# Layer-norm roots on GpSimd, block-transposed softmax sums and a 49-row cross stack in a decoder layer

**Trace summary.** How to read it: one execution, slowest core, us unless ns; L and a number is a source line. 1 busy time by engine, 2 the same in 40 slices (tenths; PEclk the granted TensorE clock), 3 DMA queues, 4 the chain that set the end, 5 groups by cost and what they waited for, 6 DMA issues and landing times.

```text
span 302.4 us, 4091 instructions; the slowest of 8 cores (295.2 to 302.4 us)
## 1 busy us (share of the span) xinstructions
PE 253.1 (84%) x1346; PEld 169.8 (56%) x1346; DVE 198.8 (66%) x618; ACT 126.8 (42%) x208; POOL 114.1 (38%) x81
## 2 busy tenths in 40 slices
PE   6199697698869889499968993989989879999993
PEld 5188484443646536265564442535348658989882
DVE  7977965348789899459725973755848995333136
ACT  1242324353322440236833660657997423343310
POOL 8500821606408642000660340046485542363033
PEclk9879687959999999779995998799999988999999
DMA  6970769405865108300095576723333442222003
GB/s 159 279 109 3 169 151 213 104 24 138 182 165 131 38 24 182 44 3 0 3 131 103 161 185 78 103 40 86 129 92 122 135 141 69 69 72 69 1 2 139
DMA packets 27429, 30.63 MB, mean 101 GB/s; under 512 B 4616, under 2 KB 16520, under 8 KB 27400
## 3 DMA queue, kind: packets, MB, share of 16 engines
q1 hardware_dynamic: 27408, 30.37, 43.0%
HBM read 24.23 MB, written 5.90 MB: 100 GB/s over the span
## 4 chain that ended last, share of the span: by engine, by line
PE 52%; DVE 17%; DMA 16%; ACT 6%; issue 5%; SPq 2%; POOL 0%; ACTq 0%; DVEq 0%
PE proj L959 9%; PE down L1141 9%; PE up L1125 7%; PE score L1067 6%; PE score L1070 5%; PE max L1036 4%; PE heads_ps L1092 3%; DMA recip<-inverse_rows 3%; DMA cross_q_stack<-cross_q_rows 3%; ACT probs L683 2%; DMA cross_q_stack<-cross_shift_rows 2%; DMA self_q_stack<-self_q_rows 2%; DVE recip L895 2%; PE sums_ps L1092 2%; DMA inverses<-sums 2%
## 5 line engine op out<-in xcount | busy, mean ns | idle before, releaser
L865 DVE CUSTOM_DVE_ANT_0 max<-max,mask_q 128x256 f32<-128x256 f32 x128 | 50.5, 452 | 12.9 <-issue 12.6
L683 ACT ACTIVATE probs<-score,padc_f 128x512 f32<-128x512 f32 x56 | 37.4, 689 | 33.8 <-PE score L1070 33.2
L1067 PE MATMUL score<-cross_q_stack,cross_k_stack 97*128 97x512 f32 x56 | 28.1, 516 | 14.6 <-DMA cross_q_stack<-cross_shift_rows 8.5
L1141 PE MATMUL down<-w1r,hid 128*128 128x512 f32 x128 | 34.7, 411 | 3.4 <-DVE hid L929 3.3
L1036 PE MATMUL max<-cross_k_blocks,q 128*128 128x512 f32 x64 | 35.3, 567 | 2.3 <-DVE cross_row_max L865 1.9
L929 DVE CAST hid<-h 128x256 fp32r<-128x256 f16 (+1 forms) x28 | 17.9, 650 | 26.2 <-ACT h L733 24.8
L1125 PE MATMUL up<-xf,w0r 128*128 128x256 f32 (+1 forms) x224 | 33.4, 299 | 0.1
L1125 PEld LDWEIGHTS up<-xf,w0r 128*128 128x128 f32 x224 | 30.9, 190 | 3.8 <-ACT xf L722 0.8
L568 POOL TENSOR_TENSOR w1r<-stage,w1r 128x1024 fp32r<-128x1024 f32 x8 | 19.1, 2392 | 32.7 <-ACT w1r L629 32.7
L608 POOL TENSOR_SCALAR cross_k_blocks<-cross_k,cross_block_mask 128x256 fp32r<-128x256 f32 x16 | 14.5, 925 | 38.6 <-PE max L1036 30.7
L1141 PEld LDWEIGHTS down<-w1r,hid 128*128 128x128 f32 x128 | 23.6, 195 | 9.1 <-DVE hid L929 2.6
(11 more groups left out here) (153 smaller groups left out, 445.4 us busy)
## 6 DMA issues: line engine op xcount, KB each, us to landing
stage<-in_w SPq DMA_DIRECT2D x16, 512.0 KB, 3.9
self_q_stack<-self_q_rows SPq DMA_DIRECT2D x12, 256.0 KB, 6.6
cross_q_stack<-cross_q_rows SPq DMA_DIRECT2D x12, 256.0 KB, 6.5
self_q_rows<-q SPq DMA_DIRECT2D x8, 256.0 KB, 3.2
cross_q_rows<-q SPq DMA_DIRECT2D x8, 256.0 KB, 3.1
x_keep<-in_x SPq DMA_DIRECT2D x4, 256.0 KB, 5.4
probs<-in_self_wq SPq DMA_DIRECT2D x2, 512.0 KB, 8.8
stage<-in_ctx_t SPq DMA_DIRECT2D x2, 512.0 KB, 8.6
```

What stands on the lines that cost most here:

```text
L683: act.activation(probs[:, place, u % 4, :], score_bank(A, m, u)[1][:, :], ACT.Exp, bias=pad, scale=A.scale).then_inc(A.exp_done, 1)
L865: mx = dve.tensor_tensor_reduce(one, one, mask_q[m][:, qt, :], 1.0, -FLOOR, ALU.add, ALU.max, A.row_max[:, qt, blk + j, c:c + 1])
L1067: mm = pe.matmul(out, A.k_stack[m][:, 0 if A.causal else g, kt * P:(kt + 1) * P], A.q_stack[m][:, qt, g * DC:(g + 1) * DC, :], start=True, ...
L1141: mm = pe.matmul(down_ps[t][:, :], hid[:, n % RING, t * P:(t + 1) * P], w1r[f // 4 % 3][h][:, f % 4, :], start=(f == 0 and h == 0), stop=( ...
```

**Old kernel.**

| | before |
|---|---|
| median of 3 runs | 305.58 us (303.86 to 307.19) |
| the profiled execution: span of the slowest core | 302.4 us (cores 295.2 to 302.4) |
| PE / DVE / ACT / POOL busy | 84% / 66% / 42% / 38% |
| granted TensorE clock, median by die | 0.926, 0.935 |
| chain that ended last | PE 52%, DVE 17%, DMA 16%, ACT 6%, issue 5% |

**Task.**

```python
def _layernorm(x, axis=-1, eps=1e-05):
    m = jnp.mean(x, axis=axis, keepdims=True)
    v = jnp.var(x, axis=axis, keepdims=True)
    return (x - m) / jnp.sqrt(v + eps)
...
scores = where(causal, q @ k.T / sqrt(32), min)          # self, one k and v for 16 heads
ctx = softmax(scores) @ v;  x = x + ctx @ out_w.T + out_b
...
scores = where(mask | padding, -inf, q @ k.T / 4)        # cross, 8 groups of 4 heads
out = softmax(scores) @ v;  x = x + out @ Wo.T + bo
...
D = gelu(x16 @ W0.T + bias0).astype(float16)             # x16: layernorm(x) in float16
x = x + (D @ W1.T + bias1).astype(float16)
```

**Patch.** Three parts. The Newton iteration for the inverse root on VectorE becomes an addition and a power on GpSimd. Softmax sums are transposed in 32 x 32 blocks, so that each stands in one column, and the reciprocal is taken of 16 (self) or 32 (cross) columns; in self attention the inverses are transposed back, in cross attention values are multiplied in the transposed form and then transposed back. That replaces in cross attention the copies by ScalarE, the DMA round trip of the sums (sequence 0) and the lane shuffle (sequence 1). The cross stack puts its shift in row 48 of 49, not in row 96 of 97 with zeros between, so the stacks need no clearing.

```diff
-SHIFT_ROW = 96
-STACK = 97
+        self.shift_row, self.stack = 3 * head_dim, 3 * head_dim + 1
...
 SYNC_ORDER: gather_sums, spill_inverses and spread_inverses C0.0-1 go
-split_low 3, bias_residual S0.0, split_low 4-5, bias_residual S0.1, split_low 6-8, bias_residual S1.0, query_mask 0, split_low 9,
-k_spread C0, clear_stack 0, bias_residual S1.1, clear_stack 1, query_mask 1, k_spread C1, split_low 10, normalise C0.0, head_low C0.0,
-split_low 11, bias_residual C0.0, normalise C0.1, bias_residual C0.1, head_low C0.1, split_low 12-15, bias_residual C1.0, split_low 16,
-bias_residual C1.1, split_low 17-27
+root S0, set_ones 0-1, split_low 3, bias_residual S0.0, root S1, split_low 4-5, bias_residual S0.1, split_low 6-8, bias_residual S1.0,
+query_mask 0, split_low 9, root C0, k_spread C0, bias_residual S1.1, query_mask 1, root C1, k_spread C1, split_low 10, head_low C0.0,
+split_low 11, bias_residual C0.0, bias_residual C0.1, head_low C0.1, ffn_root 0.0.1, split_low 12-15, bias_residual C1.0, split_low 16,
+bias_residual C1.1, split_low 17-21, ffn_root 1.0, split_low 22, ffn_root 1.1, split_low 23-27
 SCALAR_ORDER: take_heads C0.0-1 and odd_lanes C1.0-1 go
 VECTOR_ORDER: even_lanes and invert_rows go; "invert C0.0, normalise C0.0" stand in their places; ffn_stats ahead of each ffn_norm
...
-            for m in range(B):
-                pool.memset(CROSS.k_stack[m][0:SHIFT_ROW, :, :].bitcast(F32), 0.0).then_inc(stacks_set, 1)
...
-                pool.memset(CROSS.k_stack[m][SHIFT_ROW:STACK, :, :].bitcast(F32), 1.0).then_inc(ones_set, 1)
+            def set_ones(m):
+                pool.memset(CROSS.k_stack[m][:, :, :].bitcast(F32), 1.0).then_inc(stacks_set, 1)
+
+            def root(A, m):
+                pool.wait_ge(halves_set, 1)
+                pool.wait_ge(A.ln_step, 2 * NT * (m + 1))
+                roots(m, range(NT), A.eps_added, A.rooted, m + 1)
...
+            def roots(m, tiles, eps_added, rooted, count):
+                cols = slice(tiles[0], tiles[-1] + 1)
+                pool.tensor_scalar(var_eps[:, m, cols], mv[:, m, cols, 1], EPS, None, ALU.add).then_inc(eps_added, 1)
+                pool.wait_ge(eps_added, count)
+                pool.tensor_tensor(rstd[:, m, cols], var_eps[:, m, cols], minus_half[:, cols], ALU.pow).then_inc(rooted, 1)
...
-                inverse_root(dve, mv[:, cols, 1], n, (rstd[:, cols], square[:, cols], half_var[:, cols]), step, base + 2 * n)
...
             def norm_apply(A, m):
-                dve.wait_ge(A.ln_step, (5 * NT + 6) * (m + 1))
+                dve.wait_ge(A.rooted, m + 1)
...
+            def invert(A, m, t):
...
+                if A.causal:
...
+                    dve.transpose(recip[:, :], sums_ps[:, :]).then_inc(A.sums_turned, 1)
+                    dve.wait_ge(A.sums_turned, k + 1)
+                    dve.reciprocal(inverses[:, 0, :], recip[:, :].rearrange("p (n b) -> p n b", b=32)[:, :, 0]).then_inc(A.recip_done, 1)
+                    dve.wait_ge(A.recip_done, k + 1)
+                    dve.transpose(recip[:, :].rearrange("p (n b) -> p n b", b=32), inverses[:, 0, :].unsqueeze(2).broadcast_to([P, 16, 32])).then_inc(A.turned_back, 1)
                 else:
...
+                    dve.transpose(turned[:, 0:512], even_ps[:, :]).then_inc(A.sums_turned, 1)
+                    dve.transpose(turned[:, 528:1040], odd_ps[:, :]).then_inc(A.sums_turned, 1)
+                    dve.wait_ge(A.sums_turned, 2 * (k + 1))
+                    dve.reciprocal(inverses[:, :, :], turned[:, 16:1040].rearrange("p (h n b) -> p h n b", h=2, b=32)[:, :, :, 0]).then_inc(A.recip_done, 1)
...
             def normalise(A, m, t):     # cross
+                    lanes = recip[:, :].rearrange("p (n b) -> p n b", b=32)
+                    for h, first in ((0, 0), (1, 528)):
+                        values = turned[:, first:first + 512].rearrange("p (n b) -> p n b", b=32)
+                        own = slice(A.HD * h, A.HD * (h + 1))
+                        dve.tensor_tensor(lanes[:, :, own], values[:, :, own], inverses[:, h, :].unsqueeze(2).broadcast_to([P, 16, A.HD]), ALU.mult).then_inc(divided, 1)
...
+                    dve.transpose(heads[:, :], recip[:, :]).then_inc(A.heads_ready, 1)
...
-                mm = pe.matmul(out, A.k_stack[m][:, 0 if A.causal else g, kt * P:(kt + 1) * P],
+                mm = pe.matmul(out, A.k_stack[m][0:A.stack, 0 if A.causal else g, kt * P:(kt + 1) * P],
```

More of the change, by code:

```diff
@@ L42 @@
 LAG = 2
+FFN_NORMS = [(0, 0, 1), (1, 0), (1, 1)]
 class Attention:
@@ L77, in __init__ @@
         assert self.NU == len(self.max_units)
-        self.by_dma = lambda m, t: not causal and m == 0
-        self.copies = lambda m, t: sum(1 if self.by_dma(*divmod(k, NT)) else 2 for k in range(NT * m + t + 1))
         self.groups_of_tile = [sum(g[0] <= t for g in self.groups) for t in range(NT)]
@@ L89, in spread @@
     return ap.unsqueeze(1).broadcast_to([ap.shape[0], times, ap.shape[1]])
[L92 to L107, removed]
 SYNC_ORDER = """
@@ L133 @@
[L133 to L136, removed]
@@ new lines @@
+exponential S0.4-10, head_high S0.0, exponential S0.11, q_high S1.1, split_high 8, head_high S0.1, k_high C0, split_high 9,
+shift_copy S1.0, v_bias C0, exponential S1.0-2, turned_high C0.0, exponential S1.3, turned_high C0.1, shift_copy S1.1, q_high C0.0,
+exponential S1.4-7, q_high C0.1, exponential S1.8, head_high S1.0, exponential S1.9-11, shift_copy C0.0, head_high S1.1,
+exponential C0.0-1, k_high C1, exponential C0.2-9, v_bias C1, exponential C0.10-15, turned_high C1.0-1, split_high 10, shift_copy C0.1,
@@ new lines @@
+split_high 11, q_high C1.0-1, exponential C0.16-23, head_high C0.0, exponential C0.24-30, shift_copy C1.0, exponential C0.31,
+exponential C1.0-9, head_high C0.1, exponential C1.10-11, shift_copy C1.1, split_high 12, exponential C1.12-13, split_high 13,
+exponential C1.14-19, split_high 14, exponential C1.20-23, split_high 15, exponential C1.24-28, split_high 16, exponential C1.29-31,
+ffn_turned 0-1, head_high C1.0, split_high 17, gelu 0, split_high 18, gelu 1-3, split_high 19, gelu 4, head_high C1.1, split_high 20,
@@ L141 @@
+gelu 5, split_high 21, gelu 6-7, split_high 22, gelu 8-9, ffn_turned 2-3, gelu 10-11, split_high 23, gelu 12-14, split_high 24, gelu 15-17,
+split_high 25, gelu 18, split_high 26, gelu 19-25, split_high 27, gelu 26-27
 """
@@ new lines @@
+q_low C0.1, max_scan C0.12-13, head_low S1.0, max_scan C0.14-15, shifts C0.0, invert S1.1, max_scan C0.16, max_scan C0.17, normalise S1.1,
+max_scan C0.18-19, add_residual S1.0, head_low S1.1, max_scan C0.20, k_low C1, max_scan C0.21, add_residual S1.1, max_scan C0.22-26,
+norm_stats C1, max_scan C0.27-29, norm_apply C1, v_for_use C1, max_scan C0.30-31, shifts C0.1, turned_low C1.0-1, invert C0.0,
+normalise C0.0, q_low C1.0, max_scan C1.0-9, q_low C1.1, max_scan C1.10-16, shifts C1.0, max_scan C1.17-19, invert C0.1, normalise C0.1,
@@ L157 @@
+max_scan C1.20, add_residual C0.0, max_scan C1.21-31, shifts C1.1, add_residual C0.1, ffn_stats 0.0.1, ffn_norm 0.0.1, invert C1.0,
+normalise C1.0, head_low C1.0, invert C1.1, normalise C1.1, hidden 0, hidden 1, hidden 2-3, add_residual C1.0, hidden 4, head_low C1.1,
+ffn_stats 1.0, ffn_norm 1.0, add_residual C1.1, hidden 5-7, ffn_stats 1.1, ffn_norm 1.1, hidden 8-27
 """
@@ L225, in build @@
         x_keep = sb(es, "x_keep", [P, B, NT, D], F32)
[L226 to L230, removed]
+        stats = sb(es, "stats", [P, B, NT, 6], F32)
+        mv = sb(es, "mv", [P, B, NT, 2], F32)
+        var_eps = sb(es, "var_eps", [P, B, NT], F32)
+        rstd = sb(es, "rstd", [P, B, NT], F32)
+        minus_half = sb(es, "minus_half", [P, NT], F32)
         gate = sb(es, "gate", [P, 6], F32)
@@ L272, in build @@
             SELF.mask_k0 = sb(early, "self_mask_k0", [P, NT, S], BF16)
-            SELF.k_stack = [sb(early, f"self_k_stack{m}", [STACK, SELF.KB, S], F32R) for m in range(B)]
-        sums = sb(es, "sums", [P, 2, 512], F32)
-        k_stack1 = sb(es, "cross_k_stack1", [STACK, CROSS.KB, S], F32R)
+            SELF.k_stack = [sb(early, f"self_k_stack{m}", [SELF.stack, SELF.KB, S], F32R) for m in range(B)]
+        turned = sb(es, "turned", [P, 2 * 512 + 16], F32)
+        k_stack1 = sb(es, "cross_k_stack1", [P // 2, CROSS.KB, S], F32R)
         bias1 = SELF.bo
@@ L301, in build @@
         with ExitStack() as early:
-            SELF.q_stack = [sb(early, f"self_q_stack{m}", [STACK, NT, SELF.NH, P], F32R) for m in range(B)]
+            SELF.q_stack = [sb(early, f"self_q_stack{m}", [SELF.stack, NT, SELF.NH, P], F32R) for m in range(B)]
         with ExitStack() as early:
-            CROSS.q_stack = [sb(early, "cross_q_stack", [STACK, NT, CROSS.NH, P], F32R)] * B
+            CROSS.q_stack = [sb(early, "cross_q_stack", [CROSS.stack, NT, CROSS.NH, P], F32R)] * B
         w0r.append([sb(es, f"w0r2{n}", [P, DC, 512], F32R) for n in range(2)])
@@ L332, in build @@
```

(142 more changed lines are left out.)

96 lines of the change are left out of this document (26 added, 70 removed).

**Outcome.** The kernel now needs 11.4% more time.

| | before | after |
|---|---|---|
| median of 4 runs | 305.08 us (303.86 to 307.19) | 342.93 us (337.94 to 346.47) |
| ratio | | 1.1139, 95% interval 1.1009 to 1.1269 |
| profiled span | 302.4 us | 336.2 us |
| PE / DVE / ACT / POOL busy | 253.1 / 198.8 / 126.8 / 114.1 us | 282.5 / 174.7 / 122.2 / 107.5 us |
| granted TensorE clock, by die | 0.926, 0.935 | 0.873, 0.868 |

The account below looks back on a forecast made before the run. The path was taken to switch between engines, mostly VectorE where the change acts. Gains of 5 + 2 + 3 + 4 less 3 us of GpSimd waits made 11 us, taken as 10: 295.5 us, in 288 to 303.

Parts of the forecast that it names:

- The 49-row stack has as many columns to stream as the 97-row one, so I give its matmuls nothing.: Cross-attention score matmuls: cutting the stack from 97 to 49 rows leaves the columns to stream unchanged, so 0 us.
- I count 5 us gained: Start, root chain to last x_norm, 8.5 us: GpSimd root of 1 to 2 us, two x_norm about 1 us each.
- charged with 1 us for S1 and 2 us for the FFN: GpSimd's fixed order: S1 root behind a residual addition, 1 us lost; first FFN root ahead of a weight split, 2 us.
- The prediction's slower case: FFN root holds back the weight split 5 us, starving the weight feed; upstream gains vanish: 309 us; slower by over 1%, 0.06.
- The softmax sums: Transposed sums and smaller reciprocals gain 2 us in self attention, 3 us in cross first batch, 4 us in second.
- 14 us before its charges: Gains counted over the whole kernel: 5 us start, 2 self attention, 3 and 4 cross attention, before 3 us of GpSimd waits.

**Why the prediction was wrong.**

**"The 49-row stack has as many columns to stream as the 97-row one, so I give its matmuls nothing."** This is the step that failed, and it is the main cause of the outcome: the 49-row score matmul made the kernel slower. With 97 rows put back and all else changed, the ratio was 1.0121 in place of 1.1139; with 49 rows put alone into the kernel before it was 1.0802. One row decides: with 65 rows the changed kernel took 309.08 us, with 64 rows 340.24 us. Counting columns left out the neighbours. The score matmul stands between 128-row matmuls, and the trace shows what it costs there: its weights were no longer loaded ahead, the matmul behind it started later, and a unit of score, mask and maxima matmul took 0.99 us against 0.71 to 0.80 at a granted clock of 1.00 and 1.69 against 1.30 at 0.50. Over 64 units, 0.19 to 0.28 us each is an estimate of 12 to 18 us, and more where the clock is low, at 0.39 us each.

Why the border lies between 64 and 65 rows no run shows. It is not a price by rows: at a granted clock of 0.50 the score matmul took 0.79 us with 64 rows and 0.63 with 65.

**The clock, which the prediction did not speak of.** In both kernels TensorE stands 4 to 5 us for the stack at the start of C1.0, and the granted clock is 0.50 behind it. With 97 rows the matmuls started at 188.25 and were back at a clock of 1.00 at about 193 us (0.74 us for a maxima matmul at 192.82, 0.58 at 193.66); in the changed kernel with 97 rows put back it was 190.6 and 197.1. With 49 rows they started at 207.37 and stayed at 0.50 until about 238 us, although the records show TensorE busy throughout: the granted clock was 0.50 in the stretches from 210 to 220 and from 220 to 234 us, and still from 234 to 238. It rose within a run of twelve 128-row projection matmuls that had begun at 233.46. Over the stage from the start of C0.1 to that of C1.0 it was 0.69 where it had been 0.86, and the kernels with 64 and 65 rows differ in the same way there, 0.58 against 0.86, with 43.0 us against 28.7 for the stage. So the few rows are paid twice, in gaps of their own and in matmuls at half the clock, among them ones that the change did not touch (heads_ps, the product of exponentials and values, eight of them in 1.87 us where it was 0.99). The kernel with the longer gaps between weight loads (32.8 us of "issue" ahead of those of the score matmul, against 10.2) is the one that stays low; why the clock stayed low is not shown beyond that, and the two shares were not separated by a run: no run held the clock fixed.

**"I count 5 us gained" at the start.** The prediction put a root of two small GpSimd operations and two x_norm of 1 us each in place of the VectorE chain. The root did get faster: the last x_norm ended at 11.0 us, not 14.7, although two of them took 4.02 us beside the setting of the stacks on GpSimd, where they had taken 1.00. Nothing came of it, because the first key copy on ScalarE waits for the biases by DMA and ran at 21.46 us, before at 21.21. TensorE idled meanwhile, 5.73 us, and came back at a lower clock (0.73 where it was 1.00), so that 48 projection matmuls took 7.88 us in place of 6.01.

**The roots' places in GpSimd's list, charged with 1 us for S1 and 2 us for the FFN.** That such waits would cost time was right, the terms were too small. VectorE stood 3.94 us for the S1 root and, with 97 rows put back, 6.62 and 3.16 us for the last two FFN roots, which the prediction did not look at; and the first FFN normalisation, now beside a weight split, took 5.09 us for two tiles where it had taken 1.00. With the S1 root and the three FFN roots moved in GpSimd's list, and 97 rows, the kernel took 294.27 us, ratio 0.9781. The places are worth 3.5% with 97 rows and 3.4% with 49, about 10 us against the 3 charged. The prediction's slower case, 309 us from a weight split held back, named a cost of this kind; the measured loss is mainly another, since the same places with 97 rows gave 307.98 us.

**The softmax sums.** Their prices held: a transposition of 128 x 512 takes 0.67 to 0.72 us, the reciprocal of 32 columns 0.35 and that of 16 columns 0.25. Only the two products were dear in the tiles of sequence 1, 2.94 and 1.39 us beside GpSimd's splits against 0.77 in sequence 0. ScalarE's copies and the DMA trip are gone, and VectorE's busy time fell from 198.8 to 174.7 us. With 97 rows and the roots moved the change is worth 2.2% (1.4 to 3.0%), 6.6 us, where the prediction counted 14 us before its charges, the 5 us of the start among them. Which of the gains arrived was not separated.

The forecast of 295.5 us missed by 47 us: about 31 us (1.1139 less 1.0121, of 305 us) are the term that was set to zero, 7 the charges of 3 us that were 10, and 7 the gains that did not arrive. The ratio puts the kernel at 339.8 us, 3 us under the median of its runs, and that covers the rest. The time with 97 rows and the roots moved, 294.27 us, is close to the forecast by luck: it is another kernel, on a chip where the kernel before took 301.37 us.

**What to carry to other kernels.**

Fewer rows in a contraction saved no time here, and with 64 and 49 rows they made each unit of three matmuls 0.39 us longer at a granted clock of 0.50. Before shrinking an operand, compare its row count with that of the matmuls next to it, and try it with a row of zeros more (65 for 64) to tell a border from the size. When an operation moves to another engine with a fixed list, its price can be small beside what stands ahead of it there (here a root of 1 us, and waits for it of up to 6.62 us): look up when its input arrives and what that engine does at that time, for every place and not for the first alone. An earlier start was worth only as much as the next thing that arrives by DMA let through: x_norm ended 3.7 us earlier, and the first key copy behind it, which waits for the biases, ran at 21.46 us in place of 21.21.

**What the runs showed of the hardware.**

- Between 128-row matmuls, a score matmul of 64 rows costs the kernel as much as one of 49, and one of 65 as much as one of 97: 340.24 and 342.93 against 309.08 and 307.98 us. At the border one unit of three matmuls goes from 1.30 to 1.69 us at a granted clock of 0.50.
- TensorE can be busy without a break in the records and keep a granted clock of 0.50 for some 31 us (207.4 to 238 us, 49 rows), where the same lists with 97 rows were back at 1.00 after 6.5 us (190.6 to 197.1), and the kernel before after some 5 us (188.25 to 193).
- A power of two columns on GpSimd takes 0.72 us (0.56 to 0.58 for one), and with its addition about 1 us; the Newton iteration for two columns took 2.6 us on VectorE at 209.5 to 212.1 us of the kernel before, and 8.2 us at 5.3 to 13.5 us.
- VectorE's normalisation of two tiles took 1.00 us in the kernel before and 5.09 us beside GpSimd's weight split of 4.87 us.
